# Reading the scores for the row maxima one bank or two banks at a time

## The diff under test

One VectorE instruction reads two neighbouring banks, the 1024 keys of one head and query tile, and writes the row's maximum. The combination of two half maxima is left out, the maxima alternate between two areas by job, and TensorE waits once for each pair of banks. The places of the output copy, the division and the splitting among the reductions are now counted in pairs.

```diff
...
         probs = [[slots[:, F, h * SEQ:(h + 1) * SEQ] for h in range(QH)],
                  [part(xn_next[:, :, :], "p i d -> p (i d)")[:, h * SEQ:(h + 1) * SEQ] for h in range(2)] +
                  [wl23[:, 0, h * SEQ:(h + 1) * SEQ] for h in range(2)]]
-        half_max = gain[:, 0:2 * UNITS].rearrange("p (a u) -> p a u", a=2)
-        row_max, neg_max = gain[:, 2 * UNITS:3 * UNITS], gain[0:UNITS, P:2 * P]
+        row_max = gain[:, 0:2 * UNITS].rearrange("p (a u) -> p a u", a=2)
+        neg_max = gain[0:UNITS, P:2 * P]
         max_rest = shift[0:UNITS, 0:P]
         max_parts = [shift[0:UNITS, P:P + 64].bitcast(BF16), shift[0:UNITS, P + 64:2 * P].bitcast(BF16),
                      heads[0:UNITS, 0:64].bitcast(BF16)]
...
             def max_tile(job, i, n):
 
                 st, h, half = stacks[job % QUADS], n // 2, n % 2
-                f = job * 2 * UNITS + i * 2 * QH + n
-                if f >= 4:
-                    pe.wait_ge(maxed, f - 3)
+                f = job * UNITS + i * QH + n // 2
+                if f >= 2 and n % 2 == 0:
+                    pe.wait_ge(maxed, f - 1)
                 if job and i == 0 and n == 3:
                     pe.wait_ge(max_read, job)
                 pe.matmul(psum[:, 4 + n % 4, :], st[0:K_MAX, 0, h, i * P:(i + 1) * P],
...
                 pe.wait_ge(ld_stack[job % QUADS], 16 * LOADS * (job // QUADS + 1))
 
             def turn_max(job):
-                pe.wait_ge(max_found, job + 1)
-                pe.transpose(psum[0:UNITS, 7, 0:P], row_max, ident[:, :]).then_inc(max_turned, 1)
+                pe.wait_ge(maxed, (job + 1) * UNITS)
+                pe.transpose(psum[0:UNITS, 7, 0:P], row_max[:, job % 2, :], ident[:, :]).then_inc(max_turned, 1)
 
             def group(job, a, ip):
 
...
                 link(dve.tensor_tensor(v3[b], v3[b], per_column(rows[:, R_BV:R_BV + D]), ALU.add))
                 dve.tensor_tensor(v3[b], v3[b], token_mask, ALU.mult).then_inc(v3_ready, 1)
 
-            def max_half(job, i, n):
-
-                if job and i == 0 and n == 0:
-                    dve.wait_ge(max_found, job)
-                dve.wait_ge(scored, job * 2 * UNITS + i * 2 * QH + n + 1)
-                at = i + n // 2 * TT
-                dve.tensor_reduce(half_max[:, n % 2, at:at + 1], psum[:, 4 + n % 4, :], AX.X, ALU.max).then_inc(maxed, 1)
-
-            def close_max(job):
-
-                dve.wait_ge(maxed, (job + 1) * 2 * UNITS)
-                if job:
-                    dve.wait_ge(max_turned, job)
-                dve.tensor_tensor(row_max, half_max[:, 0, :], half_max[:, 1, :], ALU.max).then_inc(max_found, 1)
+            def max_row(job, i, h):
+
+                dve.wait_ge(scored, job * 2 * UNITS + i * 2 * QH + 2 * h + 2)
+                at, bank = i + h * TT, 4 + 2 * (h % 2)
+                dve.tensor_reduce(row_max[:, job % 2, at:at + 1], psum[:, bank:bank + 2, :].rearrange("p a t -> p (a t)"),
+                                  AX.X, ALU.max).then_inc(maxed, 1)
 
             def split_max(job):
 
...
                                   .to_broadcast([P, 4, QH, HD]), ALU.mult).then_inc(normalized, 1)
 
             for i in range(TT):
-                for n in range(2 * QH):
-                    max_half(0, i, n)
-            close_max(0)
+                for h in range(QH):
+                    max_row(0, i, h)
             for i in range(LEAD - TT):
-                for n in range(2 * QH):
-                    if i == 0 and n == 3:
+                for h in range(QH):
+                    if i == 0 and h == 1:
                         split_max(0)
-                    max_half(1, i, n)
+                    max_row(1, i, h)
             for g in range(JOBS * TT):
                 half, ip = divmod(g, TT // 2)
                 max_job, max_i = divmod(g + LEAD, TT)
-                if max_i == 0 and max_job <= JOBS:
-                    close_max(max_job - 1)
-                for n in range(2 * QH):
-                    if max_i == 0 and n == 3 and max_job <= JOBS:
+                for h in range(QH):
+                    if max_i == 0 and h == 1 and max_job <= JOBS:
                         split_max(max_job - 1)
-                    if ip == 0 and half and n == QH + 1:
+                    if ip == 0 and half and h == 2:
                         take_out(half - 1)
-                    if ip == 1 and half and n == 2:
+                    if ip == 1 and half and h == 1:
                         divide_out(half - 1)
                     if max_job < JOBS:
-                        max_half(max_job, max_i, n)
+                        max_row(max_job, max_i, h)
             take_out(2 * JOBS - 1)
             divide_out(2 * JOBS - 1)
             dve.wait_ge(normalized, 2 * JOBS)
```

More of the change, by code:

```diff
@@ L358, in build @@
         scored, maxed = sem("scored"), sem("maxed")
-        max_found, max_turned, max_read = sem("max_found"), sem("max_turned"), sem("max_read")
+        max_turned, max_read = sem("max_turned"), sem("max_read")
         max_split, max_stored = sem("max_split"), sem("max_stored")
```

## What the kernel has to compute

```python
q = (xn @ q_w + q_b).reshape(Bx, Tx, H, -1)      # Bx 2, Tx 1024, H 16
k = (xn @ k_w + k_b).reshape(Bx, Tx, H, -1)
att = jnp.einsum('bnhl,bmhl->bnmh', q, k)
att = att + (1.0 - mask) * -1000000.0
att = jax.nn.softmax(att, axis=2)
v = ((xn @ v_w + v_b) * src_mask[:, :, None]).reshape(Bx, Tx, H, -1)
y = jnp.einsum('bnmh,bmhl->bnhl', att, v).reshape(Bx, Tx, Dx)
```

## Where the time went without the edit

| what | value |
|---|---|
| time, median of 3 runs | 2358.64 us (2352.68 to 2361.54) |
| profiled execution, its own time | 2349.02 us |
| span of the profile | 2347.3 us |
| busy of the span: TensorE (PE) | 1937.2 us, 83% |
| busy of the span: VectorE (DVE) | 1930.3 us, 82% |
| busy of the span: ScalarE (ACT) | 1206.4 us, 51% |
| VectorE, maxima over 512 keys (L790) | 512 instructions, 314.6 us, 682 ns each |
| TensorE, matmuls for the maxima (L552) | 512 instructions, 214.4 us |
| PE, DVE, ACT busy in the 50 us from 2000 us | 46.22, 41.99, 31.69 us |
| PE, DVE busy in the 60 us from 1840 us | 52.18, 59.73 us, granted clock 0.50 |

### One profiled run, no edit

One profiled execution on the slowest core, in us unless ns is written; L12 is line 12 of the kernel. 1 busy time (PEld: TensorE's weight loads), 2 busy tenths in 40 slices (PEclk: granted clock), 3 DMA queues, 4 the chain that ended last, 5 costly groups with the idle time before them and its releaser, 6 DMA issues.

```text
span 2347.3 us, 19214 instructions
## 1 busy us (share of the span) xinstructions
PE 1937.2 (83%) x5976; PEld 782.3 (33%) x5976; DVE 1930.3 (82%) x2217; ACT 1206.4 (51%) x2149; POOL 1160.0 (49%) x585
## 2 busy tenths in 40 slices
PE   6797989879798888788888888876665899999984
PEld 2232434334342323233332323324453223333323
DVE  2577989799998999898989998894957888888805
ACT  3545454544555555454555555432453246666673
POOL 1566866778787777687787777761001100000000
PEclk9798999989999999999999999998777679999997
DMA  5132222122222222122222222230001912330001
GB/s 188 51 136 60 68 65 64 54 69 71 64 72 69 76 69 75 57 67 69 68 73 67 75 70 69 67 134 26 1 0 66 163 15 29 41 44 2 2 1 36
DMA packets 78667, 146.38 MB, mean 62 GB/s; under 512 B 11774, under 2 KB 16830, under 8 KB 78028
## 3 DMA queue, kind: packets, MB, share of 16 engines
q1 hardware_dynamic: 78564, 145.15, 22.7%
HBM read 135.52 MB, written 9.01 MB: 62 GB/s over the span
## 4 chain that ended last, share of the span: by engine, by line
PE 50%; DVE 25%; POOL 11%; issue 7%; ACT 5%; DMA 2%; SPq 0%; POOLq 0%; DVEq 0%
PE psum L1378 14%; DVE hbuf L1928 11%; POOL hbuf L1129 7%; PE psum L586 5%; PE psum L1255 4%; DVE hbuf L1913 4%; PE psum L552 4%; PE psum L572 4%; DVE gain L790 3%; PE psum L1172 2%; PE psum L1358 2%; PE psum L1371 2%; PE psum L1231 2%; PE psum L1279 2%; PE psum L1160 1%
## 5 line engine op out<-in xcount | busy, mean ns | idle before, releaser
L1129 POOL TENSOR_TENSOR hbuf<-hbuf,cbuf 128x1024 f32<-128x1024 f32 x384 | 902.5, 2354 | 396.2 <-ACT hlast L1740 197.0
L1378 PE MATMUL psum<-hbuf,ident 128*128 128x512 f32 x1536 | 792.5, 640 | 137.7 <-POOL hbuf L1129 137.6
L1732 ACT ACTIVATE psum<-slots,cols 128x512 f32<-128x512 f32 x768 | 524.6, 686 | 477.2 <-DVE hbuf L1928 474.3
L1913 DVE TENSOR_TENSOR hbuf<-slots,psum 128x1024 f32<-128x1024 f32 x384 | 460.9, 1201 | 97.9 <-PE psum L1358 48.2
L1928 DVE TENSOR_TENSOR_SCAN hbuf<-psum,hlast,hbuf 128x512 f32<-128x512 f32 x384 | 470.7, 1267 | 13.7 <-ACT psum L1732 13.7
L1928 DVE TENSOR_TENSOR_SCAN hbuf<-psum,hbuf 128x512 f32<-128x512 f32 x384 | 447.6, 1207 | 18.2 <-ACT psum L1732 18.1
L1378 PEld LDWEIGHTS psum<-hbuf,ident 128*128 128x128 f32 x1536 | 273.7, 196 | 459.6 <-issue 269.9
L790 DVE TENSOR_REDUCE gain<-psum 128x1 f32<-128x512 f32 x512 | 314.6, 682 | 47.4 <-PE psum L552 47.1
L552 PE MATMUL psum<-slots 99*128 99x512 bf16 x512 | 214.4, 423 | 23.7 <-DVE gain L802 12.7
L1358 PE MATMUL psum<-bcs,pick 48*128 48x512 bf16 x384 | 153.0, 399 | 57.0 <-DVE hbuf L1913 53.5
L572 PE MATMUL psum<-slots 102*128 102x512 bf16 x512 | 193.8, 386 | 6.5 <-ACT xn_flat L694 1.7
(11 more groups left out here) (248 smaller groups left out, 2067.1 us busy)
## 6 DMA issues: line engine op xcount, KB each, us to landing
cbuf<-scr_c SPq DMA_DIRECT2D x384, 256.0 KB, 3.2
slots<-scr_qk SPq DMA_DIRECT2D x96, 128.0 KB
scr_qk<-slots SPq DMA_DIRECT2D x8, 512.0 KB, 12.5
wl<-in_w SPq DMA_DIRECT2D x1, 3968.0 KB, 12.4
wl<-in_ada_w SPq DMA_DIRECT2D x1, 3584.0 KB
rows<-in_rows_in SPq DMA_DIRECT2D x3, 896.0 KB, 6.4
xt<-in_x SPq DMA_DIRECT2D x2, 1024.0 KB, 12.2
wl<-in_w SPq DMA_DIRECT2D x2, 1024.0 KB, 9.3
```

The lines of the kernel that those rows point to most:

```text
L1129: pool.tensor_tensor(hs, hs, cbuf[:, at % CRING:at % CRING + 1, :].to_broadcast([P, 2, TC]), ALU.mult).then_inc(weighed, 1)
L1378: last = pe.matmul(psum[:, q, :], ident[:, :], hbuf[:, at % RING, q, :], start=False, stop=n == NS - 1, skip_group_check=True)
L1732: act.activation(decay_bank(at, q), dts[k % 2][:, e, :], ACT.Exp, scale=coefficient(WORK[k], e, n)).then_inc(decay, 1)
L1913: dve.tensor_tensor(hbuf[:, at % RING, :, :], ws[k % 2][:, 2 * p:2 * p + 2, :], psum[:, 2 + at % 2:3 + at % 2, :].to_broadcast([P, 2, TC]) ...
```

## On the chip

Slower: a run takes 0.61% more time than it did.

| what | before | with the wide read |
|---|---|---|
| time, median of 14 runs each | 2356.18 us (2349.27 to 2362.66) | 2370.91 us (2362.34 to 2379.01) |
| ratio to before, 95% interval | | 1.0061 (1.0046 to 1.0077) |
| span of the profile | 2347.3 us | 2364.9 us |
| VectorE busy, instructions | 1930.3 us, 2217 | 1914.5 us, 1953 |

The account below looks back on a forecast made before the run. The prediction took TensorE to bound the plain attention groups, at 5.45 us each. A loss of 22 us less 9.5 us regained made about 12 us more: 2371 us, between 2356 and 2384.

Parts of the forecast that it names:

- TensorE sets the pace of the plain groups: Attention groups without division: sixteen matmuls and the weighing take TensorE 5.45 us; VectorE's reductions take 4.88 us, idling 0.57 us.
- The wide reduction: VectorE's read of 1024 keys: about 1.15 us per step in a row, ending about 1.22 us after its start.
- The stall: TensorE waiting for paired banks in three attention groups of four: about 0.5 us, or 0.65 with a weight load, 39 times.
- What comes back at the divisions and where the maxima are turned: Attention groups where TensorE waits for VectorE: 0.4 us back thirteen times, 5 us, and perhaps 2 us at the turning.
- The opening stretch: Before the attention's scores, reductions set the pace: 44 pairs might save 2.5 us if TensorE refills two banks in time.
- The main term: Loss from TensorE waiting for paired banks in 39 attention groups: 20 to 25 us, taken as 22 us in the sum.
- The way to the other side: Wide reductions free the banks before TensorE wants them, only savings are left: 2349 us; no separate chance given.

## Afterwards

### Why the prediction was right, and where its terms were off

The cause of the slowdown is that the four banks of the ring are handed over in twos, too coarsely for the burst in which TensorE fills them. A reduction over 1024 keys can start only when the second tile is there, 1.08 instead of 0.64 us into the burst of sixteen matmuls, and gives both banks back only at its end, while TensorE wants them again before that. TensorE then waits twice in each plain group, 0.39 and 0.25 us, and the group takes 6.11 instead of 5.45 us; in 39 such groups (those without a division or a turning of the maxima) that makes 25.6 us. With the 512-key reductions kept and only the waits made pairwise, VectorE's for the tiles and TensorE's for the banks, the kernel took 2390.26 us against 2352.75 us and its plain groups 6.24 us. With the wide reductions kept and only TensorE's burst cut into two of eight, by weighing in halves, it took 2353.06 us. So the handing over in pairs is enough to make the stall, and the wide read is not; VectorE's mean load never was the limit.

Point by point, for a prediction of 2371 us (2356 to 2384) where the median was 2370.91 us, 1.0061 (1.0046 to 1.0077) of before:

- That TensorE sets the pace of the plain groups and VectorE has time to spare there held: a group was 5.45 us of TensorE without a wait, with 4.88 us of reductions beside it.
- The wide reduction was put at 1.15 us when in a row and 1.22 us to its end. Three in a row took 3.49 us and one takes 1218 ns, which is 1.14 us from one to the next, so both held. The Trainium skill, in "Perfetto Trace Analysis", section "Optimizing Scalar/DVE Operations", gives about 125 ns of overhead for a VectorE instruction on PSUM and says that larger operations can improve throughput if the engine is saturated; by the traces a pair saves less, 2 x 0.61 - 1.15 = 0.07 us, and the measurement decides. The same section says that where VectorE isn't saturated but causes bubbles on other engines, "breaking up instructions may allow work to be completed sooner". The traces agree: with eight narrow reads, each free to start and to end alone, TensorE's plain group is 0.66 us shorter than with four wide ones.
- The stall was put at 0.5 us, or 0.65 us with a weight load behind the wait, for 39 groups, and 22 us were taken. It was 0.66 us, and 25.6 us in all. The larger figure was met, but not by a weight load: that starts 0.01 us before its matmul, and the matmuls behind it follow at 0.22 us again, so nothing is added by the restart. What was off were the two ends of the wait. TensorE wanted the first pair of banks back 1.97 us into the burst, where the forecast had 2.07 us, and the second pair at 2.84 us instead of 2.95 us, by the starts of its matmuls before the change; and it went on at 3.50 us, 0.06 us after the forecast end of the second reduction, 3.44 us. The changed kernel at that place:

```profile
2051.03 0.10 PEld L552 LDWEIGHTS psum<-slots 99*128 99x128 bf16 x1 [0.58 <-DVE gain L788]
2051.04 0.39 PE L552 MATMUL psum<-slots 99*128 99x512 bf16 x1
...
2051.26 0.38 PE L572 MATMUL psum<-slots 102*128 102x512 bf16 x1
```

- What comes back at the divisions and where the maxima are turned was put at 7 us. It was 2.1 + 3.7 us in twelve groups, but the last group of that kind, which has no max tiles of its own, lost 1.2 us, which leaves 4.6 us. The mechanism was right, its size too large. The forecast read a row of 1.25 us that names no releaser as the wait for the division; the timeline of the kernel before bears it out, as the division ends 0.11 us before the weighing starts, and after the change the wait in such a group is 0.97 us:

```profile
2056.95 0.42 DVE L826 TENSOR_TENSOR wl<-psum,head_scale 128x256 f32<-128x256 f32 x1
...
2057.48 1.92 PE L586 MATMUL psum<-slots,wl 128*32 128x512 f32 x16 [1.25 <-issue]
```

- The opening stretch was to give back 2.5 us, if TensorE refills two banks in time at its slow clock. By its own row, 44 pairs at 1.15 in place of 1.20 us, it was 2.2 us. Up to the first score matmul for the exponentials 0.76 us came back, and 0.72 us were lost again between it and the first weighing: from the first reduction to the first weighing both kernels took 60.3 us. This term was in effect nothing. Eighteen reductions took 21.19 us, 1.18 us from one to the next, not the 1.14 us of an unhindered row: with the granted clock at 0.50, four tiles take 2.17 us and then wait 0.18 us for a bank, nearly as long as two reductions. The timeline of the changed kernel there:

```profile
1858.98 21.19 DVE L788 TENSOR_REDUCE gain<-psum 128x1 f32<-128x1024 f32 x18
...
1860.26 2.17 PE L552 MATMUL psum<-slots 99*128 99x512 bf16 x4 [0.18 <-DVE gain L788]
```

- Not foreseen was that fewer weighings ran at a half clock in the trace after, three against five, which is worth 2.8 us. By the traces the attention lost 18.1 us between its first and last weighing, where the terms of the prediction added up to 12 us; the medians are 14.7 us apart. The forecast was also counted from a median of 2358.64 us, which with more runs became 2356.18 us. The main term came out 3.6 us larger than the 22 us taken, and of the 9.5 us that were to come back 4.9 us did not. Against that stand the 2.8 us of the clock, a starting point 2.5 us too high, and 3.4 us by which the medians lie closer together than the attention in the two traces, for which no run gives a reason. That the central figure was met within a microsecond is thus partly luck; the direction and the main term are not.
- The way to the other side, that the banks would be free in time and only savings be left, did not come about; the run with the burst cut in two shows that it would have needed another order of TensorE's work.

### What to carry to other kernels

A wider instruction that reads a ring halves the number of its slots: it starts later, by the time that its last part takes to arrive, and frees its first part later. Compare, within one burst of the producer, when each slot is wanted with when it is free; the busy shares of the two engines don't show it, as 4.6 us of work fitted easily in 5.45 us here. If the consumer has time to spare, narrow reads that overlap the burst are better, or the producer's other work must be spread between the pairs before the wide read costs nothing.

### What the runs showed of the hardware that was not expected

The two halves of the pairing are not equal, and they don't add up to the whole. With 512-key reductions that start only when both tiles of a pair are there (the late start), the kernel took 2373.58 us; with TensorE alone waiting for both banks of a pair (the late return) it took 2355.39 us, against 2352.75 us before, though both have plain groups of 5.80 us. Both together make 6.24 us groups, where 0.35 us twice would be 6.15 us.

By the traces about half of the difference between the two lies where TensorE waits for VectorE's division or for the maxima: the late start makes groups with a division 7.94 us long, the late return leaves them at 7.50 us. The other half is TensorE's clock, which falls from 2.4 to 1.2 GHz in some places inside the attention. Two stretches of the changed kernel, each with the start of a weighing after the same wait of 1.36 us for the division (L818), as windows (stretch and length, then busy time and number of instructions of PE, PEld, DVE, ACT and POOL, granted clock, DMA share, GB/s):

```profile
1984.00:1987.00 3.00, 2.90 (x16) 0.59 (x16) 1.18 (x2) 0.00 (x0) 0.00 (x0) 0.56 0.04 8
...
1930.00:1933.00 3.00, 1.49 (x13) 0.51 (x17) 2.81 (x8) 0.46 (x1) 0.00 (x0) 1.00 0.04 8
```

and their weighings in the timeline, the full-clock one first:

```profile
1931.90 1.92 PE L586 MATMUL psum<-slots,wl 128*32 128x512 f32 x16 [1.36 <-DVE wl L818]
```

```profile
1984.10 3.44 PE L586 MATMUL psum<-slots,wl 128*32 128x512 f32 x16 [1.36 <-DVE wl L818]
```

After one and the same wait the weighing took 1.92 us in one job and 3.44 us in another. In these traces the clock fell behind such waits five times in the kernel before, three times in the changed one, six times with the weighing in halves, five times with the late start, four times with both waits pairwise, and not at all with the late return. What decides between them is not settled by these runs; it moved single traces by up to 9 us, as much as the smaller terms of this study.
